# Turn and weight product of the first graph convolution, placed earlier among the next tile's sums

**Trace summary.** The page is one execution under the profiler, slowest core; times in us unless marked ns, Lnnn a source line. Parts: engine busy times, 40 slices in busy tenths (PEclk is TensorE's granted clock), DMA queues, the critical chain, the costliest instruction groups (busy, mean ns, idle before and its releaser), DMA issues.

```text
span 4739.3 us, 36533 instructions
## 1 busy us (share of the span) xinstructions
PE 2764.0 (58%) x12039; PEld 2142.9 (45%) x12039; DVE 1283.5 (27%) x2594; ACT 394.0 (8%) x1113; POOL 3031.4 (64%) x3173
## 2 busy tenths in 40 slices
PE   5545555444554554545556676776556776756667
PEld 5334444333343444334434444554445554545556
DVE  6121111111112111111212222222223333424447
ACT  7000000000000000000001000000000000100102
POOL 3666666666666666666566666666666666666652
PEclk9677777777777777777768877777778777877877
DMA  8433333333333333333333333333333333333335
GB/s 248 109 105 105 102 106 105 107 103 107 100 107 106 104 105 105 105 105 105 91 96 105 106 103 101 103 102 96 99 101 104 101 103 102 103 103 111 103 107 158
DMA packets 248736, 513.97 MB, mean 108 GB/s; under 512 B 62491, under 2 KB 141832, under 8 KB 248296
## 3 DMA queue, kind: packets, MB, share of 16 engines
q0 software_dynamic: 150048, 410.73, 31.2%
q1 hardware_dynamic: 98504, 100.82, 7.1%
HBM read 471.70 MB, written 39.64 MB: 108 GB/s over the span
## 4 chain that ended last, share of the span: by engine, by line
another core or an unknown queue 44%; PE 27%; issue 18%; DVE 7%; ACT 2%; POOL 1%; DMA 1%; DVEq 0%; SPq 0%; ACTq 0%; POOLq 0%
PE bank L1240 17%; DVE sb_big L1000 2%; PE bank L1166 2%; PE bank L1167 2%; PE bank L1516 1%; PE bank L1127 1%; PE bank L1179 1%; PE bank L1128 1%; PE bank L568 1%; PE bank L1180 1%; POOL sb_big L955 1%; DVE sb_work L1030 1%; ACT sb_work L1069 0%; DVE sb_work L1015 0%
## 5 line engine op out<-in xcount | busy, mean ns | idle before, releaser
L955 POOL DMA_INDIRECT sb_big<-T,sb_srci x3126 | 2959.8, 947 | 1546.4 <-issue 929.9
L1240 PE MATMUL bank<-sb_big 128*128 (+2 forms) x7056 | 2141.3, 444 | 419.1 <-issue 362.8
L1240 PEld LDWEIGHTS bank<-sb_big 128*128 128x128 f32 x7056 | 1528.3, 225 | 798.1 <-issue 523.1
L1000 DVE SCALAR_TENSOR_TENSOR sb_big<-sb_dstf,bank 128x2304 f32<-128x2304 f32 x196 | 498.9, 2546 | 29.9 <-issue 29.6
L1127 PE MATMUL bank<-sb_ident,sb_work 128*128 128x128 f32 x392 | 123.3, 314 | 619.9 <-DVE sb_work L1015 372.8
L1030 DVE SCALAR_TENSOR_TENSOR sb_work<-sb_bW,sb_work,bank 128x256 f32<-128x256 f32 x98 | 47.1, 481 | 1533.7 <-remote 994.3
L1127 PEld LDWEIGHTS bank<-sb_ident,sb_work 128*128 128x128 f32 x392 | 60.4, 154 | 681.9 <-DVE sb_work L1015 403.4
L1166 PE MATMUL bank<-sb_Wc,sb_work 128*128 128x256 f32 x196 | 82.0, 508 | 465.9 <-ACT sb_work L1069 268.3
L1049 DVE TENSOR_TENSOR sb_X<-sb_X,bank 128x256 f32<-128x256 f32 x98 | 41.2, 421 | 995.3 <-remote 942.4
L1166 PEld LDWEIGHTS bank<-sb_Wc,sb_work 128*128 128x128 f32 x196 | 40.4, 235 | 492.3 <-ACT sb_work L1069 284.8
L1166 PE MATMUL bank<-sb_W,sb_work 128*128 128x256 f32 x196 | 92.6, 569 | 253.7 <-ACT sb_work L1069 208.7
(11 more groups left out here) (198 smaller groups left out, 1812.3 us busy)
## 6 DMA issues: line engine op xcount, KB each, us to landing
sb_big<-T,sb_srci POOLq DMA_INDIRECT x3126
sb_work<-T SPq DMA_DIRECT2D x49, 257.0 KB
T<-sb_work SPq DMA_DIRECT2D x49, 256.0 KB
sb_work<-T SPq DMA_DIRECT2D x49, 256.0 KB
sb_X<-x SPq DMA_DIRECT2D x13, 896.0 KB, 11.5
out<-sb_X SPq DMA_DIRECT2D x9, 1024.0 KB
T<-sb_big SPq DMA_DIRECT2D x10, 899.5 KB, 10.8
sb_looks<-LO SPq DMA_DIRECT2D x23, 256.0 KB
```

What stands on the lines that cost most here:

```text
L955: pool.indirect_dma_start(out, None, table, bass.IndirectOffsetOnAxis(idx, 0)).then_inc(s.g[u % NSEM], 16)
L1000: v.scalar_tensor_tensor(t.S[:, b * K:(b + 1) * K, :], t.dstf[:, bass.ds(tj, K)].unsqueeze(2).to_broadcast([P, K, P]), float(-P * j), psum ...
L1240: mm = pe.matmul(ps.A[b][:, 0:w], t.S[:, b * K + k, :], rhs, start=(k == 0), stop=(k == K - 1))
```

**Starting point.**

- median of 3 runs: 4759.56 us (4741.1 to 4759.73)
- profiled execution, its time: 4741.1 us
- its span: 4739.3 us
- TensorE busy: 2764.0 us (58%)
- VectorE busy: 1283.5 us (27%)
- ScalarE busy: 394.0 us (8%)
- GpSimd busy: 3031.4 us (64%), of which gathers 2959.8 us
- mean granted TensorE clock: 0.757
- DMA: 513.97 MB, mean 108 GB/s

**Task.**

```python
def _gcn_conv(x, W, b, src, dst, n):
    h = x @ W
    deg = jax.ops.segment_sum(ones, dst, num_segments=n)
    dinv = jnp.where(deg > 0, jax.lax.rsqrt(deg), 0.0)
    msgs = h[src] * (dinv[src] * dinv[dst])[:, None]
    return jax.ops.segment_sum(msgs, dst, num_segments=n) + b

h = relu(layernorm(x))
h = h @ W_pre + b_pre
h = relu(_gcn_conv(h, W1, b1, src, dst, n))
h = relu(_gcn_conv(h, W2, b2, src, dst, n))
x = x + h @ W_post + b_post
h = relu(layernorm(x))
x = x + gat(h)          # attention over four heads
```

**Patch.** One constant: the turn stands behind matmul 1 instead of 7 of the next tile's 18, the weight product behind matmul 4 instead of 13. The second convolution has other tables of places, which stay as they are. After tile 97 of the first convolution both are run without matmuls between them, as before.

```diff
-PLACE1 = (7, 13)
+PLACE1 = (1, 4)
```

**Predicted.** The prediction took GpSimd's gathers in the first convolution as the bound, reached by TensorE only through ring-slot waits. It added 25 us of lost overlap to 4760 us, the rest unchanged, for 4785 us, range 4705 to 4910 us.

**Outcome.** Change in run time: +0.84%.

The changed kernel takes 4795.18 us (median of 6 runs, 4791.64 to 4805.96), the kernel before, timed beside it, 4751.38 us. The ratio is 1.0084 (95% interval 1.0068 to 1.0099): slower by 0.8%. The profiled execution after has a span of 4805.4 us. The instructions and DMA bytes are the same.

The account below looks back on a forecast made before the run.

Parts of the forecast that it names:

- The gathers set the pace: First convolution: GpSimd's 1,474 gathers in 2,100 us bound the time; TensorE reaches them only through 276.8 us of ring-slot waits.
- 25 to 38 us: First convolution: the time predicted to reach GpSimd from TensorE's lost overlap, a thirtieth to a twentieth of 764 us.
- The sum: Whole kernel: 4760 + 25 = 4785 us, with the second convolution and the tail keeping their times.
- The waits at the turn and at the product both get longer: TensorE, first convolution: waits of 482.9 us at the turn and 439.3 us at the product were both to grow.
- the 764 us of overlap counted as lost: TensorE, first convolution: 98 x 7.8 us less for inputs to become ready, per tile 5.2 at the turn, 2.6 at the product.
- A thirtieth to a twentieth of the lost overlap reaches GpSimd: First convolution: this share of 764 us was to lengthen GpSimd's time, 25 to 38 us.
- Issue limits stay as they were: GpSimd's gathers: issue limits, like the ring distance, were to stay unchanged.
- the second convolution keeps its time: Second convolution: no change in time was predicted, nor in the tail.
- The strongest way to be faster: Hidden layer's work ends six to nine matmuls earlier, a third of 276.8 us ring waits goes: about 4670 us; any faster 0.24.
- One tile was read as a wait at the product that reached the ring: One tile before the change: turn 1244.80, copy 1262.33, GpSimd on at 1262.49 after 4.77 us idle; such waits can reach the ring.
- Why a copy came 17 us after its turn: Same tile, ScalarE's copy at 1262.33 after the turn at 1244.80: the prediction gave no reason for the delay.

**Why the prediction was right in time and direction, and where its steps missed.**

The kernel became 0.8% slower, 4795 us, with 4785 us forecast in a range of 4705 to 4910. The forecast rise was 25 us, the measured one 43.8. The main cause is the order of three things in TensorE's program. In the first convolution a tile's sum gets 18 matmuls, counted from 0, and matmul 5 is the first of three that tell GpSimd that slots of the ring, into which it gathers, are free. The change put both the turn of the tile before (behind matmul 1) and its weight product (behind matmul 4) ahead of it. TensorE then has to sit through two waits, for VectorE's sum and for ScalarE's copy, before it can release a single slot. With the product behind matmul 5 instead of 4, one matmul later and nothing else moved, the kernel took 4762.0 us against 4793.96 us for the changed kernel timed beside it, ratios of 1.0017 and 1.0085 to the kernel before: by these medians four fifths of the loss hang on that one place. In the traces the stops of GpSimd (waits for a slot of over 0.6 us) in which the releasing matmul was recorded only after the stop had begun are 0 in the kernel before, 26 (111.7 us) in the changed one, 30 (144.6 us) in its repetition and 0 with the product behind matmul 5. Stops of the other kind fall at the same time, so the sum of the stops rises by 36.5 us (278.7 to 315.2), not by 111.7.

Point by point:

- The gathers set the pace, and TensorE reaches them only through the waits for a ring slot: right. These waits rose from 276.8 to 308.8 us between 200 and 2300 us, +32.0 us, inside the 25 to 38 us given for them. The sum took the lower end, 25 us, and nothing for the stretch behind the last gather.
- The waits at the turn and at the product both get longer: half wrong. The turn's rose from 482.9 to 892.4 us, the product's fell from 439.3 to 192.1 us. TensorE now meets the turn almost directly behind a finished sum and does there most of its waiting; the sum of both rose by 162.3 us, not by anything near the 764 us of overlap counted as lost.
- A thirtieth to a twentieth of the lost overlap reaches GpSimd: this gave a fitting number, but by no mechanism. Lost overlap is the wrong measure. With the turn behind matmul 1 and the product left behind 13, TensorE waited 1009 us at the turn, more than in the changed kernel, and the time did not change (0.9992). With both as close as in the changed kernel but behind matmuls 6 and 9 it did not change either (0.9998). What was missing in the prediction is the position of the release matmul against the two waits, which stands in the code and could have been read there.
- Issue limits stay as they were, and the second convolution keeps its time: right. With the product behind matmul 4 and behind matmul 5, timed side by side, the second convolution differs by 2.6 us; the profiles before and after differ there by 25.1 us (2247.6 and 2272.7), but over all eight profiled kernels, with the same code for it, it took 2246.5 to 2272.7 us, and 2266.9 us in one whose turn and product stood as before.
- The strongest way to be faster, that the hidden layer's work ends earlier and the next sum is taken at once: it did not come true. From the last sum matmul to VectorE's read of the sum took 10.5 us on average after, 8.8 before. The read does not wait for VectorE's earlier work: between 200 and 2300 us VectorE stood idle for 1127.6 us just before these reads, 228.1 before the change. It waits for TensorE's signal.
- One tile was read as a wait at the product that reached the ring, as the copy (1262.33) and GpSimd (1262.49, after 4.77 us) went on together: misread. That gather needed the release of matmul 5, recorded at 1236.93, which is 20.8 us before GpSimd stopped, and GpSimd went on before TensorE began the product (1262.76). Both had waited for signals of TensorE that came late.
- Why a copy came 17 us after its turn was left open in the prediction: partly found. With a pause of some 4 us of GpSimd after every 16 gathers all such delays vanish (turn to copy 0.8 us on average instead of 6.8, last sum matmul to read 0.5 instead of 8.8). So the delay is not time that ScalarE or VectorE need; it is gone where GpSimd is made to pause. In the kernel before, the handovers of TensorE's results (sum, turn and product) come promptly just after a stop of GpSimd and late farther on: of 60 whose matmul's record ends within three gathers of a stop, 4 come over 1 us late, and of 59 at the 10th to 15th gather 58. But with the pauses only 5 of 165 are late at the same distance from the last pause, so the number of gathers since a pause does not decide alone. Whether the stream of gathers holds the signals back under some further condition, or the pause only keeps TensorE in step with the landing gathers, is open. That a shorter ring distance (32 for 44) cost nothing speaks against a fixed price for each stop: the stops were 297.4 us in 80 instead of 278.7 in 65. What sets the some 280 to 300 us of stops that all kernels without a pause and without the loss share is not settled.
- Of the 0.8%, the 5 to 7 us behind the last gather of the first convolution were measured but not traced to one cause, and neither was the 0.17% left with the product behind matmul 5. Moving the release itself, with turn and product left in their places, was not tried.

**What to carry to other kernels.**

Where an in-order engine both consumes a ring and does side work, find the instruction that releases slots, and don't let two waits of side work stand ahead of it: one was free here, two cost 0.8%, and moving the second one matmul past the release brought four fifths back. Total wait time on the consumer says little (1079 us at turn and product together was free with the product behind matmul 13, 1084.5 us was not with it behind 4); ask of each stop of the producer whether its releasing instruction was recorded before or after the stop began.

**What the runs showed of the hardware.**

In the kernel before, TensorE's results reach the other engines late, counted from the start of the last matmul's record: 47 of 98 sums are read more than 5 us after it, 39 of 98 turns copied more than 5 us after theirs, the longest after 32.6 us, and in all 65 stops GpSimd resumes a median of 24.1 us after the matmul that releases it. Of these 128 late handovers (with the 42 from product to hidden layer) 69 arrive while GpSimd is stopped or within 1 us after, though these stretches fill 16% of the time. Signals to TensorE are not late: in all 46 tiles in which TensorE stood waiting at the turn it began 0.06 us after the end of VectorE's sum, and in all 52 in which it waited at the product 0.05 us after the end of the copy.

The Trainium skill, "TensorE: Matmul & The Clock Gate", section "The cost: per-tile semaphore tail", states that where every matmul of a group of array tiles increments a semaphore, the increments are written one after another, and each adds some 26 ns to the end of the group. No run here varied the number of increments, so none tests this. The copy at 1262.33 came 17 us behind its turn, hundreds of times that price, so the price of an increment does not explain these handovers.
